# Down product of the experts in three f32r passes, in a Mamba-2 and expert layer on eight cores

## The chip, the cores and the metric

The kernel runs on the 8 cores of one Trainium2 chip. Each core computes 128 tokens of one batch row (4 rows of 256 tokens, two halves each) and works alone: nothing is exchanged between cores. The metric is the device time of the slowest core in microseconds (us), the median of several runs. "PE" is TensorE's matmuls, "DVE" VectorE, "ACT" ScalarE, "POOL" GpSimd, "SP" SyncE.

## The reference, cut to what matters

```python
xn = layernorm(x)                                   # mean and variance of a token
# branch 1: Mamba-2, then an MLP
xz = rmsnorm(xn, ln1) @ in_proj.T                   # z (2048), x|B|C (2048+128), dt (32)
xBC = silu(conv4(xz_xBC) + conv_b)                  # causal, four taps, per channel
h_t = exp(A*dt_t)*h_{t-1} + dt_t * x_t (outer) B_t ;  y_t = h_t C_t + D*x_t
x1 = xn + rmsnorm(y * silu(z), mnorm) @ out_proj.T
s  = x1 + (silu(gate)*up) @ mlp_out.T               # gate, up = rmsnorm(x1, ln2) @ mlp_in.T
# branch 2: top-2 of 8 experts (176 wide) and a shared one (352 wide)
hid = [w_e * silu(xn@wg_e.T) * (xn@wu_e.T) for e] + [silu(xn@sg.T) * (xn@su.T)]   # 1760 wide
g  = silu(hid @ down)                               # the down product
out = x + s * g
```

## The kernel before, in words

There is no loop over tiles: every engine has its program written out, one call of a small function after the other, and the order of these calls was set by hand or by a planner. The engines meet in semaphores alone. The eight PSUM banks are dealt out by `FILL_ORDER`: each entry (say `("x", 2)`) is one filling of a bank, `await_free` waits until the bank's earlier content was read, `is_full` and `is_free` mark a filling as written and as read.

Tokens come in two parts of 128, `PRE` (the half before) and `OWN`. `normalise` (DVE) makes means and variances, POOL raises the variance to the power -0.5 (`rstd`), DVE subtracts the mean and multiplies in one instruction per part (L436), and PE transposes the result (`xr`, four transposes, L1205). `WARM` is a number of matmuls on constants that PE runs before that. `place_xr` writes the transposed tokens `xrT`.

The projection to x runs in units of 256 channels, 0 to 7, and a unit "bc". Units 2 to 7 (`X_SPLIT`) run as three passes in the type f32r: the weights are cut into a high part (`wx_hi`, rounded by ACT, L774) and a low part (`wx_lo`, the rest, POOL, L929), the tokens likewise (`xrT_hi`, ACT, and `xrT_lo`, POOL, L924), and PE sums high x high, high x low and low x high (L1038 to L1040). Other products are plain f32; a plain f32 matmul shows as two rows in the trace. The weights of x come in five transfers (`WX_CHUNKS`), units 2 and 3 in one.

Each unit goes through its taps (`first_tap` on ACT, `tap` on DVE, `add_last_tap` on POOL) and `silu_conv`. Then, for four quads q of channels: `transpose_x(q)` and `weigh_x(q)`; `scan` (DVE) and `weigh_decays` (POOL) build the decay matrices `m`; `carried(q)` and `heads_out(q)` (PE) give the two parts of y; `scale_carried` (DVE), `add_dx` (POOL) and `gated` (DVE) add them; `gate(q)` multiplies by silu(z). That last step runs on POOL for q = 0 to 2 and on DVE for q = 3, directly behind `gated(3)`: one line, L260, `g[:, q, :] * sz[:, q, :]`, both inputs in SBUF. `square` (ACT), `add_squares` (POOL), `fold_squares` (DVE) and `sum_squares` (PE) make the sum for the norm, `rstd_of_g` (POOL) its power, `scale_out` (ACT) puts `mnorm` into the weights of `project_out`, and `residual` (DVE) ends with x1.

The experts: `expert_block(b)` (PE) makes gate and up products of 352 columns, `gate_silu` (ACT) and `expert_hidden(b)` (DVE) the hidden values `h`, `hidden_t(n)` transposes them four tiles at a time on PE and copies them to `hT` on ACT (L744), and `experts_down` multiplies 14 tiles of `hT` with `wd_sb` in plain f32 (L1154). The MLP at the end (`mlp_in`, L1171 and L1174) is already in three f32r passes, with `high_part_mi` on ACT and `low_mi` on DVE (L565).

Of the kernel before, what the change touches and what calls it, by code (L numbers as in the profile page):

```python
# [12 lines left out]
P = 128  # L13
# [38 lines left out]
WX_CHUNKS = ((0,), (1, "bc"), (2, 3), (4, 5), (6, 7))  # L52
# [3 lines left out]
X_SPLIT = (2, 3, 4, 5, 6, 7)  # L56

# [20 lines left out]
def build(nc, x, wx, wgu, wz, wd, wo, mi, mo, pack_a_in, pack_b_in, pack_c_in, decay_rows, out):  # L78
    with ExitStack() as ctx:
        def sb(name, shape, dt=F32):  # L80
            return ctx.enter_context(nc.sbuf_tensor(name, shape, dt))
# [187 lines left out]
        def _(sp):  # L269
# [82 lines left out]
        def _(dve):  # L352
# [69 lines left out]
            def normalise():  # L422
# [923 lines left out]
```

## Time and profile before

| | us |
|---|---|
| median of 3 runs (lowest to highest) | 85.05 (84.77 to 85.33) |
| the profiled execution, its own time | 84.66 |
| its span, first to last instruction, slowest core | 82.8 |
| spans of the eight cores | 82.0 to 82.8 |
| PE busy | 78.1 |
| DVE, ACT, POOL busy | 57.5, 54.3, 43.7 |

The span of the profiled execution is 1.86 us shorter than its own time. The granted TensorE clock is 1.00 on all cores. Times of rows count from the start of the span; a busy share is a mean over all stages.

### The profile page before, as it was taken

Reading aid. Unit: us, or ns where it says so; the run is one execution under the profiler, and the core shown is the slowest. Engines: PE = TensorE matmul, PEld = TensorE weight load, DVE = VectorE, ACT = ScalarE, POOL = GpSimd, SP = SyncE. Lnnn points to the kernel's source line nnn. Section 1 sums busy time; section 2 is a strip of 40 time slices with the busy share of each in tenths; the row PEclk is TensorE's granted clock in tenths of the full one; section 3 lists DMA queues with packets and bytes.
Section 4 is the critical chain, followed back from the end, with each engine's and each line's share of the span. In section 5 each row is a group of like instructions: output and inputs, shape, how many; then the busy total and the mean of one; then the engine's idle time right before and its main releaser. Section 6 shows DMA issues by size and latency. Waiting matters only on the chain.

```text
span 82.8 us, 1592 instructions; the slowest of 8 cores (82.0 to 82.8 us)
## 1 busy us (share of the span) xinstructions
PE 78.1 (94%) x504; PEld 64.3 (78%) x504; DVE 57.5 (70%) x134; ACT 54.3 (66%) x125; POOL 43.7 (53%) x41
## 2 busy tenths in 40 slices
PE   5999997999999999999999999999999999999960
PEld 2336885999999666996989886598888888878950
DVE  0355735999799999979998999391544369943040
ACT  1436339959999899985897207999995077715300
POOL 1050508965853605980799789998970200970000
PEclk9999999999999999999999999999999999999999
DMA  0969999999937999999999999999999100000002
GB/s 8 262 159 273 282 317 343 318 349 313 350 143 230 210 282 245 253 210 337 402 335 352 337 344 359 301 337 349 352 333 400 44 0 0 4 8 0 0 0 63
DMA packets 4551, 19.04 MB, mean 230 GB/s; under 512 B 512, under 2 KB 1472, under 8 KB 3520
## 3 DMA queue, kind: packets, MB, share of 16 engines
q1 hardware_dynamic: 4160, 18.64, 71.6%
q10 hardware_dynamic: 384, 0.31, 1.2%
q8 instruction: 4, 0.07, 0.3%
q14 instruction: 3, 0.02, 0.1%
HBM read 18.79 MB, written 0.16 MB: 229 GB/s over the span
## 4 chain that ended last, share of the span: by engine, by line
PE 63%; DMA 10%; ACT 9%; DVE 7%; issue 3%; SPq 3%; ACTq 1%; DVEq 0%
PE bank L1078 15%; DMA wx_sb<-in_wx 10%; PE bank L1135 8%; PE bank L1154 7%; PE bank L1106 5%; PE bank L1116 5%; ACT acc L694 5%; PE bank L1171 5%; PE bank L1067 4%; PE bank L1190 4%; DVE acc L365 4%; PE bank L1090 3%; PE bank L1174 2%; ACT wx_hi L774 2%; PE bank L1126 2%
## 5 line engine op out<-in xcount | busy, mean ns | idle before, releaser
L365 DVE SCALAR_TENSOR_TENSOR acc<-bank,pack_b,acc 128x255 f32<-128x255 f32 (+2 forms) x36 | 15.0, 469 | 2.7 <-ACT acc L694 2.1
L1078 PE MATMUL bank<-wgu_sb,xr 128*128 128x352 f32 x40 | 12.7, 464 | 0.1
L920 POOL TENSOR_TENSOR acc<-acc,last_tap 128x506 f32<-128x506 f32 x6 | 7.6, 1266 | 9.2 <-DVE acc L365 9.2
L1078 PEld LDWEIGHTS bank<-wgu_sb,xr 128*128 128x128 f32 x40 | 7.3, 190 | 3.8 <-DVE acc L365 0.3
L935 POOL TENSOR_TENSOR m<-m,s_own 128x512 f32<-128x512 f32 x8 | 10.0, 1276 | 0.3 <-DVE m L381 0.3
L929 POOL TENSOR_TENSOR wx_lo<-wx_sb,wx_hi 128x512 fp32r<-128x512 f32 x6 | 7.6, 1290 | 4.8 <-ACT wx_hi L774 4.8
L381 DVE TENSOR_TENSOR_SCAN m<-m,bank 128x512 f32<-128x512 f32 x8 | 9.4, 1200 | 0.0
L694 ACT ACTIVATE acc<-bank,pack_b 128x256 f32<-128x256 f32 x16 | 9.0, 572 | 0.0
L1067 PEld LDWEIGHTS bank<-xrT,wz_sb 128*128 128x128 f32 x64 | 7.6, 192 | 0.4
L1067 PE MATMUL bank<-xrT,wz_sb 128*128 128x128 f32 x64 | 7.8, 275 | 0.0
L1135 PE MATMUL bank<-wo_sb,cp 128*128 128x256 f32 x32 | 7.6, 382 | 0.0
L1038 PE MATMUL bank<-xrT_hi,wx_hi 128*128 128x256 f32 x24 | 7.1, 295 | 0.6 <-POOL wx_lo L929 0.6
L1040 PE MATMUL bank<-xrT_hi,wx_lo 128*128 128x256 f32 x24 | 6.8, 282 | 0.0
L1039 PE MATMUL bank<-xrT_lo,wx_hi 128*128 128x256 f32 x24 | 6.7, 281 | 0.0
L733 ACT ACTIVATE wo_sb<-wo_sb,pack_c 128x256 f32<-128x256 f32 x16 | 6.7, 500 | 0.0
L716 ACT ACTIVATE wx_sb<-bank,factor 128x352 f32<-128x352 f32 x5 | 2.8, 552 | 5.9 <-PE bank L1078 5.8
L1196 PE MATMUL bank<-warm 128*128 128x512 bf16 x15 | 5.7, 547 | 1.0 <-POOL warm L951 1.0
L1154 PE MATMUL bank<-wd_sb,xsT 128*128 128x256 f32 (+1 forms) x28 | 6.5, 379 | 0.0
L1135 PEld LDWEIGHTS bank<-wo_sb,cp 128*128 128x128 f32 x32 | 5.8, 190 | 0.7
L697 ACT ACTIVATE last_tap<-bank,pack_b 128x253 f32<-128x253 f32 x12 | 5.9, 491 | 0.0
L1154 PEld LDWEIGHTS bank<-wd_sb,xsT 128*128 128x128 f32 (+1 forms) x28 | 5.2, 190 | 0.7
L1038 PEld LDWEIGHTS bank<-xrT_hi,wx_hi 128*128 128x128 f32 x24 | 4.5, 188 | 1.0 <-issue 0.8
(140 smaller groups left out, 172.8 us busy)
## 6 DMA issues: line engine op xcount, KB each, us to landing
wgu_sb<-in_wgu SPq DMA_DIRECT2D x5, 704.0 KB, 16.4
wz_sb<-in_wz SPq DMA_DIRECT2D x2, 1024.0 KB, 16.6
m<-decay_rows SPq DMA_DIRECT2D x2, 1024.0 KB, 11.1
wo_sb<-in_wo SPq DMA_DIRECT2D x2, 1024.0 KB, 21.0
mi_sb<-in_mi SPq DMA_DIRECT2D x2, 1024.0 KB, 29.4
wd_sb<-in_wd SPq DMA_DIRECT2D x2, 896.0 KB, 25.3
wx_sb<-in_wx SPq DMA_DIRECT2D x3, 512.0 KB, 9.7
cp<-decay_rows SPq DMA_DIRECT2D x2, 512.0 KB, 12.6
```

What stands on the lines that cost most here:

```text
L365: ins = dve.scalar_tensor_tensor(a, pb[:, jj * SEQ:jj * SEQ + SEQ - s], conv_w[:, tile, TAPS - 1 - s:TAPS - s], a, ALU.mult, ALU.add)
L381: made(dve.tensor_tensor_scan(place, place, bank[FILLS["eye"][0]][:, :], 0.0, ALU.mult, ALU.add), "scanned")
L694: ins = act.activation(conv_place(unit, jj), pb[:, jj * SEQ:jj * SEQ + SEQ], ACT.Identity, bias=conv_b[:, tile:tile + 1], scale=conv_w[:, ...
L920: made(pool.tensor_tensor(place, place, last_tap_place(unit)[:, :, TAPS - 1:SEQ], ALU.add), "last_tap_ready")
L929: pool.tensor_tensor(wx_lo[:, n, :], wx_sb[:, WX_AT[unit]:WX_AT[unit] + WX_SIZE[unit]], wx_hi[:, n, :].bitcast(F32), ALU.subtract).then_in ...
L935: made(pool.tensor_tensor(m[:, d, :, :], m[:, d, :, :], s_own[:].unsqueeze(1).to_broadcast([P, 4, P]), ALU.mult), "m_ready")
L1038: pe.matmul(pb[:, at], hi[:, k, cols], xrT_hi[:, k, :], start=(k == 0), stop=False)
L1040: ins = pe.matmul(pb[:, at], lo[:, k, cols], xrT_hi[:, k, :], start=False, stop=(k == KH - 1))
L1067: ins = pe.matmul(pb[:, n * P:n * P + P], wz_sb[:, k, j * P:j * P + P], xrT[:, k, P:SEQ], start=(k == 0), stop=(k == KH - 1))
L1078: ins = pe.matmul(pb[:, 0:BLK], xrawT[:, k, :], w[:, gu, k, :], start=(k == 0), stop=(k == KH - 1))
L1135: ins = pe.matmul(pb[:, 0:HID], g[:, q, n * P:n * P + P], wo_sb[:, j, :], start=(j == 0), stop=(j == CT - 1))
L1154: ins = pe.matmul(pb[:, 0:HID], hT[0:size, t, :], wd_sb[0:size, t, :], start=(t == 0), stop=(t == FT - 1))
```

## The change

1. The down product runs in three f32r passes. ACT rounds the hidden tiles to `hT_hi` as it copies them, DVE makes `hT_lo` (`low_hidden_t`, one input in PSUM, one in SBUF). The weights are split in four pieces of 4, 3, 4 and 3 tiles (`WD_PIECES`): the high part on ACT (`high_part_wd`), the low part on POOL (`low_part_wd`, both inputs in SBUF). `wd_hi` lies over the taps' buffer `acc`, `wd_lo` in `wd_sb`'s own place. 14 plain matmuls become 42.
2. `low_xr` and the low part of unit 2 move from POOL to DVE; unit 2 is a transfer of its own, units 3 to 5 are one.
3. The means are subtracted (DVE) between the variance and its power; after the power, DVE multiplies `PRE` and ACT multiplies `OWN`. The weighing of `wdg` goes from ACT to POOL.
4. `FILL_ORDER` and the order of calls on all engines and of the loads on SP are new.

```diff
-WX_CHUNKS = ((0,), (1, "bc"), (2, 3), (4, 5), (6, 7))
+WX_CHUNKS = ((0,), (1, "bc"), (2,), (3, 4, 5), (6, 7))
+WD_PIECES = ((0, 4), (4, 7), (7, 11), (11, FT))
...
+                for i in (PRE, OWN):
+                    made(dve.tensor_scalar(xr[:, i, :], x_sb[:, i, :], mean_var[:, i, 0:1], None, ALU.subtract), "centred")
                 reached(dve, "rstd_ready")
-                for i in (PRE, OWN):
-                    made(dve.tensor_scalar(xr[:, i, :], x_sb[:, i, :], mean_var[:, i, 0:1], rstd3[:, i:i + 1], ALU.subtract, ALU.mult), "normed")
+                reached(dve, "centred")
+                made(dve.tensor_scalar(xr[:, PRE, :], xr[:, PRE, :], rstd3[:, PRE:PRE + 1], None, ALU.mult), "normed")
...
+            def low_hidden_t(n):
+                reached(dve, f"ht_high{n}")
...
+                ins = dve.tensor_tensor(hT_lo[:, at, :], pb[:, 0:full * P].rearrange("p (m t) -> p m t", m=full), hT_hi[:, at, :].bitcast(F32), ALU.subtract)
...
+            def high_part_wd(n):
+                act.wait_ge(loaded_wd[2 * WD_PIECES[n][0] // FT], 16)
...
+                act.activation(wd_hi[:, tiles, :], wd_sb[:, tiles, :], ACT.Copy).then_inc(high_wd[n], 1)
...
+            def scale_own():
+                reached(act, "centred", 2)
+                reached(act, "rstd_ready")
+                made(act.activation(xr[:, OWN, :], xr[:, OWN, :], ACT.Copy, scale=rstd3[:, OWN:OWN + 1]), "own_normed")
...
             def mlp_silu(b):
...
+                await_full(act, "down")
...
+            def low_part_wd(n):
+                pool.wait_ge(high_wd[n], 1)
+                tiles = slice(*WD_PIECES[n])
+                pool.tensor_tensor(wd_lo[:, tiles, :], wd_sb[:, tiles, :], wd_hi[:, tiles, :].bitcast(F32), ALU.subtract).then_inc(split_wd[n], 1)
...
             def experts_down(tiles):
...
-                    ins = pe.matmul(pb[:, 0:HID], hT[0:size, t, :], wd_sb[0:size, t, :], start=(t == 0), stop=(t == FT - 1))
+                    pe.matmul(pb[:, 0:HID], hT_hi[0:size, t, :], wd_hi[0:size, t, :], start=(t == 0), stop=False)
+                    pe.matmul(pb[:, 0:HID], hT_hi[0:size, t, :], wd_lo[0:size, t, :], start=False, stop=False)
+                    ins = pe.matmul(pb[:, 0:HID], hT_lo[0:size, t, :], wd_hi[0:size, t, :], start=False, stop=(t == FT - 1))
```

In the new order PE runs, from quad 3's transposes on: `transpose_x(3)`, `carried(2)`, `hidden_t(0)`, `heads_out(2)`, `expert_block(3)`, `carried(3)`, `hidden_t(1)`, `project_out(0)`, `heads_out(3)`, `expert_block(4)`, `project_out(1)`, `hidden_t(2)`, `project_out(2)`, `hidden_t(3)`, the two halves of `project_out(3)` with `sum_squares` between them, tiles 0 to 3 of the down product, `transpose_x1`, tiles 4 to 6, `mlp_in(0, 0)`, tiles 7 to 13, and the rest of the MLP. ACT runs `square(2)`, `gate_silu(4)`, `square(3)`, `scale_out(2)`, `scale_out(3)`, `high_part_wd(1)`, `high_part_mi(0, 0)`, `high_part_wd(2)`, `high_part_wd(3)`, `hidden_t(2)`, `hidden_t(3)`.

The first place is DVE shortly after the tokens are transposed, from `negate_dt` on. Before:

```order
L466 SCALAR_TENSOR_TENSOR c_<-v 128x64
L470 TENSOR_SCALAR u<-e 128x64
L474 SCALAR_TENSOR_TENSOR c_<-u,e 128x64
L478 SCALAR_TENSOR_TENSOR c_<-e,c_ 128x64
L483 TENSOR_TENSOR c_<-c_,lnu 128x64
L487 SCALAR_TENSOR_TENSOR dt<-v,c_ 128x64
L492 SCALAR_TENSOR_TENSOR lnu<-dt,pack_b 128x64
```

The same place after the change:

```order
L492 TENSOR_SCALAR u<-e 128x64
L496 SCALAR_TENSOR_TENSOR c_<-u,e 128x64
L469 TENSOR_TENSOR xrT_lo<-xrT,xrT_hi 128x512
L534 MAX top<-score 128x8
L465 TENSOR_SCALAR xn<-x_sb,mean_var,rstd 128x256
L474 TENSOR_TENSOR wx_lo<-wx_sb,wx_hi 128x512
L538 MAX_INDEX top_i<-top,score 128x8
L539 TENSOR_SCALAR weights<-top 128x1
L500 SCALAR_TENSOR_TENSOR c_<-e,c_ 128x64
```

The two low parts now stand on DVE, ahead of the steps that end in dt.

The second place is POOL from its gates on, down to the power for the norm of g (`norms`). Before:

```order
L942 TENSOR_TENSOR cp<-cp,xsT 128x512 x2
L260 TENSOR_TENSOR cp<-cp,wz_sb 128x512
L935 TENSOR_TENSOR m<-m,s_own 128x512 x4
L942 TENSOR_TENSOR cp<-cp,xsT 128x512
L260 TENSOR_TENSOR cp<-cp,wz_sb 128x512 x2
L942 TENSOR_TENSOR cp<-cp,xsT 128x512
L948 TENSOR_TENSOR m<-m 128x512 x2
L961 TENSOR_TENSOR norms<-norms,power 128x1
```

After:

```order
L267 TENSOR_TENSOR cp<-cp,wz_sb 128x512 x2
L1013 TENSOR_TENSOR cp<-cp,xsT 128x512
L1006 TENSOR_TENSOR m<-m,s_own 128x512
L267 TENSOR_TENSOR cp<-cp,wz_sb 128x512
L1013 TENSOR_TENSOR cp<-cp,xsT 128x512
L1019 TENSOR_TENSOR m<-m 128x512
L1001 TENSOR_TENSOR wd_lo<-wd_sb,wd_hi 128x1024
L1019 TENSOR_TENSOR m<-m 128x512
L1001 TENSOR_TENSOR wd_lo<-wd_sb,wd_hi 128x768
L1032 TENSOR_TENSOR norms<-norms,power 128x1
```

Two of the four new pieces stand ahead of the power, the first directly behind `add_squares(1)`.

The third place is DVE in the same stretch, around its own gate (`cp<-cp,wz_sb`). Before:

```order
L411 TENSOR_TENSOR cp<-bank,cp 128x512
L400 SCALAR_TENSOR_TENSOR wx_sb<-bank,mask,wx_sb 128x176 x2
L403 SCALAR_TENSOR_TENSOR wx_sb<-bank,factor,wx_sb 128x176 x2
L411 TENSOR_TENSOR cp<-bank,cp 128x512
L417 TENSOR_TENSOR cp<-bank,cp 128x512 x2
L260 TENSOR_TENSOR cp<-cp,wz_sb 128x512
L548 TENSOR_TENSOR m<-m 128x256
```

After:

```order
L427 TENSOR_TENSOR cp<-bank,cp 128x512
L421 TENSOR_TENSOR cp<-bank,cp 128x512
L427 TENSOR_TENSOR cp<-bank,cp 128x512
L267 TENSOR_TENSOR cp<-cp,wz_sb 128x512
L410 SCALAR_TENSOR_TENSOR wx_sb<-bank,mask,sg 128x176 x2
L413 SCALAR_TENSOR_TENSOR wx_sb<-bank,factor,sg 128x176 x2
L569 TENSOR_TENSOR hT_54<-bank,hT_53 128x4x128
```

The gate now stands ahead of `expert_hidden(3)` and `expert_hidden(4)` instead of behind them.

## Rows read from the trace of the kernel before

**Rows 1.** The page's first and fourth part: engine busy time; chain that ended last.

```profile
PE 78.1 (94%) x504; PEld 64.3 (78%) x504; DVE 57.5 (70%) x134; ACT 54.3 (66%) x125; POOL 43.7 (53%) x41
...
PE 63%; DMA 10%; ACT 9%; DVE 7%; issue 3%; SPq 3%; ACTq 1%; DVEq 0%
```

**Rows 2.** Timeline, several engines, first 14 us: start, length, engine, line, tiles, idle before.

```profile
5.53 0.74 DVE L436 TENSOR_SCALAR xr<-x_sb,mean_var,rstd 128x256 f32<-128x256 f32 x2 [0.85 <-POOL rstd L957]
...
6.09 0.67 PE L1205 MATMUL bank<-pack_a,xr 128*128 128x128 f32 x4
...
11.72 0.63 ACT L774 ACTIVATE wx_hi<-wx_sb 128x512 fp32r<-128x512 f32 x1 [1.48 <-DMA wx_sb<-in_wx]
...
12.43 1.27 POOL L929 TENSOR_TENSOR wx_lo<-wx_sb,wx_hi 128x512 fp32r<-128x512 f32 x1 [3.07 <-ACT wx_hi L774]
...
8.19 4.56 PE L1046 MATMUL bank<-xrT,wx_sb 128*128 128x256 f32 x20
...
13.94 0.36 PE L1038 MATMUL bank<-xrT_hi,wx_hi 128*128 128x256 f32 x1 [0.60 <-POOL wx_lo L929]
```

**Rows 3.** Windows view, 8 to 12 us: busy per engine, then clock, DMA share, GB/s.

```profile
8.00:12.00 4.00, 4.00 (x22) 3.56 (x22) 2.32 (x9) 1.07 (x5) 1.27 (x1) 1.00 1.01 300
```

**Rows 4.** Timeline of PE, 23 to 25 us and 61 to 64 us.

```profile
23.14 0.36 PE L1038 MATMUL bank<-xrT_hi,wx_hi 128*128 128x256 f32 x1
...
24.66 1.95 PE L1067 MATMUL bank<-xrT,wz_sb 128*128 128x128 f32 x16
...
61.31 1.89 PE L1154 MATMUL bank<-wd_sb,xsT 128*128 128x256 f32 x8
63.03 1.03 PE L1135 MATMUL bank<-wo_sb,cp 128*128 128x256 f32 x4
```

**Rows 5.** Timeline of PE, 43.9 to 56 us.

```profile
43.93 1.04 PE L1090 MATMUL bank<-pack_a,xsT 128*128 128x128 f32 x8
44.81 0.60 PE L1126 MATMUL bank<-pack_a,wx_sb 128*128 128x128 f32 x4
45.24 1.06 PE L1106 MATMUL bank<-s_pre,x_state 128*128 128x128 f32 x8
46.23 1.09 PE L1116 MATMUL bank<-m,xdt 128*64 128x128 f32 x16
...
48.69 4.90 PE L1078 MATMUL bank<-wgu_sb,xr 128*128 128x352 f32 x16
53.51 1.97 PE L1116 MATMUL bank<-m,xdt 128*64 128x128 f32 x32
55.41 0.66 PE L1126 MATMUL bank<-pack_a,wx_sb 128*128 128x128 f32 x4
```

**Rows 6.** Timeline of DVE and POOL, 58.6 to 61.7 us, one instruction per row.

```profile
58.76 0.69 DVE L417 TENSOR_TENSOR cp<-bank,cp 128x512 f32<-128x512 f32 x1 [2.62 <-POOL cp L942]
59.49 1.02 DVE L260 TENSOR_TENSOR cp<-cp,wz_sb 128x512 f32<-128x512 f32 x1
...
58.69 1.28 POOL L948 TENSOR_TENSOR m<-m 128x512 f32<-128x512 f32 x1
...
60.11 1.53 POOL L948 TENSOR_TENSOR m<-m 128x512 f32<-128x512 f32 x1
```

**Rows 7.** Timeline of POOL, ACT and DVE: pace of their long instructions, and two powers.

```profile
49.53 3.73 POOL L935 TENSOR_TENSOR m<-m,s_own 128x512 f32<-128x512 f32 x3 [0.33 <-DVE m L381]
...
64.68 0.55 POOL L961 TENSOR_TENSOR norms<-norms,power 128x1 f32<-128x1 f32 x1 [3.04 <-DVE norms L552]
70.31 1.46 POOL L965 TENSOR_TENSOR norms<-norms,power 128x1 f32<-128x1 f32 x1 [5.08 <-DVE norms L582]
...
53.37 3.29 ACT L733 ACTIVATE wo_sb<-wo_sb,pack_c 128x256 f32<-128x256 f32 x8
...
67.08 1.99 ACT L828 ACTIVATE mi_hi<-mi_sb 128x1024 fp32r<-128x1024 f32 x2
...
67.81 2.35 DVE L565 TENSOR_TENSOR mi_lo<-mi_sb,mi_hi 128x1024 fp32r<-128x1024 f32 x2
...
70.14 2.40 DVE L565 TENSOR_TENSOR mi_lo<-mi_sb,mi_hi 128x1024 fp32r<-128x1024 f32 x2
```

**Rows 8.** Groups by line and form: count, busy us, mean ns of one, idle before.

```profile
L388 DVE TENSOR_TENSOR x_state<-bank,w_dt 128x512 f32<-128x512 f32 x4 | 2.7, 682 | 0.4 <-PE bank L1090 0.4
...
L559 DVE SCALAR_TENSOR_TENSOR x_state<-bank,norms,xn 128x256 f32<-128x256 f32 x1 | 0.5, 483 | 0.8 <-PE bank L1135 0.8
...
L738 ACT ACTIVATE m<-cp 128x512 f32<-128x512 f32 x4 | 2.5, 624 | 0.0
```

More of the change, by code:

```diff
@@ L206, in build @@
         decays_in = [sem(f"decays_in{n}") for n in range(2)]
+        high_wd, split_wd = ([sem(f"{n}_wd{k}") for k in range(len(WD_PIECES))] for n in ("high", "split"))
         high_mi = [sem(f"high_mi{n}") for n in range(MBLK)]
@@ L394, in expert_hidden @@
                 await_read(dve, ("g", b))
+                for unit in {0: (0,), 1: (0, 1), 2: (1, "bc"), 3: ("bc", 2), 4: (2,)}[b]:
+                    await_full(dve, ("x", unit))
                 reached(dve, "comb_ready" if b < NE // 2 else "factor_step")
@@ L657, in _ @@
-            gated(0)
-            scan(4)
-            gated(1)
-            scan(5)
-            scan(6)
-            scan(7)
-            scale_carried(2)
+            scale_carried(1)
+            weigh_x(2)
+            gated(0)
+            gated(1)
+            scale_carried(2)
+            weigh_x(3)
+            scan(7)
+            expert_hidden(2)
+            gated(2)
+            scale_carried(3)
+            gated(3)
             expert_hidden(3)
             expert_hidden(4)
-            scale_carried(3)
@@ L667, in _ @@
-            gated(2)
-            gated(3)
+            low_hidden_t(0)
+            fold_squares(3)
             fold_squares(0)
-            fold_squares(3)
+            low_hidden_t(1)
             variance_g()
+            low_mi(0, 0)
             residual()
+            low_hidden_t(2)
             place_x1()
-            low_mi(0, 0)
+            variance_1()
+            low_hidden_t(3)
             low_mi(0, 1)
-            variance_1()
             low_mi(1, 0)
@@ L883, in _ @@
             silu_z(2)
-            scale_x(1)
             scale_x(2)
-            hidden_t(0)
-            gate_silu(4)
-            square(0)
             scale_x(3)
-            gate_silu(3)
-            hidden_t(1)
             scale_out(0)
             scale_out(1)
+            square(0)
+            gate_silu(3)
             square(1)
+            hidden_t(0)
+            high_part_wd(0)
+            hidden_t(1)
+            square(2)
+            gate_silu(4)
+            square(3)
             scale_out(2)
-            square(2)
@@ L897, in _ @@
             scale_out(3)
+            high_part_wd(1)
+            high_part_mi(0, 0)
+            high_part_wd(2)
+            high_part_wd(3)
+            hidden_t(2)
             hidden_t(3)
-            hidden_t(2)
-            square(3)
-            high_part_mi(0, 0)
             place_x1()
+            square_x1()
+            high_part_mi(1, 0)
             high_part_mi(0, 1)
-            high_part_mi(1, 0)
-            square_x1()
+            high_part_mi(1, 1)
             silu_experts()
-            high_part_mi(1, 1)
@@ L908, in _ @@
             mlp_silu(0)
+            mlp_hidden_t(0)
             mlp_silu(1)
-            mlp_hidden_t(0)
             mlp_hidden_t(1)
@@ L995, in _ @@
             gate(pool, 0)
-            weigh_decays(4)
-            weigh_decays(5)
-            weigh_decays(6)
+            gate(pool, 1)
+            add_dx(2)
             weigh_decays(7)
-            add_dx(2)
-            gate(pool, 1)
             gate(pool, 2)
@@ L1004, in _ @@
             add_squares(1)
+            low_part_wd(0)
             add_squares(2)
+            low_part_wd(1)
             rstd_of_g()
+            low_part_wd(2)
+            low_part_wd(3)
             rstd_of_1()
@@ L1253, in _ @@
             project_out(3, range(2, 4))
+            experts_down(range(0, 4))
+            transpose_x1()
             experts_down(range(4, 7))
-            transpose_x1()
+            mlp_in(0, 0, ("mg", 0))
             experts_down(range(7, FT))
-            mlp_in(0, 0, ("mg", 0))
             mlp_in(0, 1, ("mu", 0))
```

254 lines of the change are left out of this document (143 added, 111 removed).

## The prediction

> **What bounds the kernel now.** I read the page's busy times first, then the chain of waits, then PE's timeline from end to end. PE is busy for 78.1 of 82.8 us and makes 63% of the chain [rows 1]. From 8.19 us on it runs through with one clear hole, 0.60 us at 13.34, where unit 2 waits for its low part on POOL [rows 2]. So PE's own work sets the time, and another engine matters only where PE comes to wait for it. That makes two questions: how much shorter PE's work becomes, and whether the new helpers on ACT, POOL and DVE let PE wait near the end.
>
> **PE's work.** Plain f32 runs four tiles of the down product in 63.03 - 61.31 = 1.72 us, 0.43 each; twelve f32r passes of the same width take 24.66 - 23.14 = 1.52 us, 0.127 each [rows 4]. Fourteen tiles cost 14 x 0.43 = 6.02 us now and 42 x 0.127 = 5.33 after, so 0.7 us go. The 1.52 us hold the start-up of a group; twelve passes without it would be nearer 1.44 (an estimate: the start-up taken as the 0.08 by which the first row of rows 4, 0.36, is longer than the usual 0.28 of a pass), 0.12 each, and then 1.0 us go. I take 0.85.
>
> **The start.** The multiplication after the power starts at 5.53 and the transposes at 6.09 [rows 2]. The first half is ready at the same time as before, since DVE does one instruction of the same size after the power; the second comes about 0.3 us earlier (the two took 0.74), which the four transposes (0.67) use for 0.1 at most. Bounds 0 to 0.3; I take 0.1. The subtractions themselves lie in the 0.85 us in which DVE waits for POOL's power.
>
> **Unit 2.** ACT waits 1.48 us for the transfer of units 2 and 3, to 11.72 [rows 2]. Unit 2 alone is 256 KB less, at 300 GB/s [rows 3] 0.87 us, so it lands near 10.85. High part 0.63, then the low part on DVE instead of POOL: half of a 1024-column piece, 1.17 to 1.2 [rows 7], so 0.6 against 1.27. The unit could start near 12.2. But it now stands directly behind units 0 and 1, ahead of "bc" and the cumulative sums, so PE is there at 8.1 + 2 x 1.76 = 11.6 (20 rows in 4.4 us). The hole is still about 0.5. I take a gain of 0.1, with bounds of 0.6 (hole gone) and a loss of 0.3. The first expert block now comes ahead of unit 3 and waits for its own weights; I count nothing for it, with 0 to 0.5 as bounds. Behind the two low parts on DVE stand the steps to dt; the three passes of unit 2 cover them.
>
> **The end: what is new beside PE.** ACT rounds 3584 columns of weights, at 0.95 per 1024 [rows 7] 3.3 us. POOL makes the low parts at 1.24 per 512 [rows 7], 8.7 us. DVE makes four low parts of hidden tiles from PSUM, at 0.6 to 0.68 per 512 [rows 8] some 2.3 us. All three engines have that much idle time in the last 30 us, so by volume it is hidden. What isn't free is the order, and one more thing.
>
> **VectorE and GpSimd lock each other out.** In rows 6 DVE asks for its gate (both inputs in SBUF) at 59.49, while POOL is in an instruction that began at 58.69 and takes 1.28. DVE's gate takes 1.02 instead of some 0.6 (half of a 1024-column piece [rows 7]) and ends at 60.51; POOL's next instruction, due at 59.97, takes until 61.64. `gated` just before, with one input in PSUM, ran its normal 0.69 beside the same POOL instruction. The power at 70.31 took 1.46, beside two long DVE instructions with both inputs in SBUF, where the other took 0.55 [rows 7]. So a DVE instruction with two SBUF inputs waits for the end of POOL's instruction, and the other way round. The Trainium skill (SBUF — State Buffer, section "Who interferes with whom") says the same as a rule: such an instruction and a GpSimd instruction that reads SBUF share a read port, and whichever comes second blocks until the first has finished. By that rule, which the trace's 1.02 agrees with, the sum is the one below; were the two only slowed by sharing, the gate would cost 1.0 and the sum would be that of the first rival.
>
> **The new pieces meet the gate.** POOL's instructions were 1.3 us at most; `low_part_wd(0)` is 2 x 1.24 to 2 x 1.28, 2.5 us. I count from the start of quad 3's transposes on PE.
> - PE: transposes 0.88, carried 0.99, hidden 0.43, heads 0.95, an expert block 2.41, carried 0.99, hidden 0.43 [rows 5], project_out 1.72 (the same shape as the four tiles in rows 4), heads 0.95: 9.75. Add 0.2 for the drain and 0.73 from `gated(3)` to the gate's request [rows 6]: 10.7.
> - POOL: DVE ends two `weigh_x` and `gated(0)` at 1.65 (three of 0.6, begun 0.25 before zero, and 0.1), then POOL runs seven instructions back to back, gates 0 and 1, add_dx 2, weigh_decays 7, gate 2, add_dx 3, add_squares 1, at 1.24: 10.3. `low_part_wd(0)` starts there; its high part is ready, as ACT does it over a microsecond earlier.
>
> So the long piece begins 0.4 us ahead of the request and holds DVE until 12.85; the gate ends at 13.4 instead of 11.25.
>
> What is queued behind it: on DVE `expert_hidden(3)` and `(4)`, 1.25 us; on ACT `square(3)`, and behind that `scale_out(2)` and `(3)`.
> - PE comes to `hidden_t(2)` at 9.75 + 2.41 + 1.72 = 13.9, and needs both hidden blocks: 14.7. Wait 0.8.
> - ACT: square 0.5, eight scales 3.2 [rows 7, 8]. `scale_out(2)` ends at 15.7; PE wants `project_out(2)` at 15.15. Wait 0.5.
> - `scale_out(3)` ends at 17.2, the high part of piece 1 at 17.95, POOL's low part (1.9) at 19.85. Only behind it stands the power for g, and DVE's `low_mi(0, 0)`, ready at 19.05, takes the port first: 1.2. Power 0.5, residual 0.5 [rows 7, 8]: 22.1. PE has then done project_out 2 and 3, sum_squares and tiles 0 to 3 by 21.2. Wait 0.9.
>
> Together 2.2 us. Later pieces and `low_mi` alternate in the same way up to the MLP; PE's other work covers them, or, if `low_mi(1, 1)` comes behind POOL's last products, `mlp_hidden_t(0)` waits up to 0.7 more. I take 0.
>
> **The sum.** -0.85 - 0.1 - 0.1 + 2.2 = +1.15 us on the profiled execution's 84.66, so 85.8; its runs' median is 0.39 higher, so the forecast is 86.2, within 85.5 to 87.
>
> **The rivals.**
> - *The gate slips in before the piece.* The margin is 0.4 us after some ten microseconds of counting on two engines. If DVE's scans are late by over half a microsecond, or wd's high part comes over a microsecond late, POOL is still in `add_squares(1)` when DVE asks, and DVE goes next, as in rows 6. The waits of 0.8 and 0.5 go, the last shrinks to about 0.5 (low_part_wd(1) at 12.9 on, power and low_mi in its way). Sum -1.05 + 0.5 = -0.55: 84.5. For it speaks that POOL's chain starts from DVE, which is dense there; against it that every count above put POOL first.
> - *All of it is hidden.* The low parts come early enough that PE meets no wait, and unit 2's hole goes as well: -1.0 - 0.1 - 0.5 = -1.6: 83.5. For it speaks that ACT and POOL have the time by volume; against it rows 6 and that the power for g now stands behind piece 1, which stands behind all of `scale_out`.
> - *The low parts are the bound.* POOL's four pieces with DVE's four low_mi pieces in alternation, 8.7 + 4.7 us, run from 10.3 to beyond the point where PE wants tiles 11 to 13, and the MLP waits for the last low_mi: +2.5, 87.6. It decides from the point at which piece 1 starts after 18.
>
> **How the numbers follow.** Forecast 0.46, gate slips in 0.26, all hidden 0.20, low parts bound 0.08. About 1% is what a measurement here can tell from no change, 84.2 to 85.9. Faster: all hidden and a quarter of the second, 0.27. Same: the rest of the second and the lower end of the forecast, 0.27. Slower: 0.46. The range has to reach to the all-hidden case, since both signs hold much of the chance: 83.6 to 87.0. The forecast's own range is 85.5 to 87.
>
> **What would show it.** In the profile after: POOL's first `wd_lo` piece runs when DVE's gate is asked for, and the gate's row is over 2 us long (step right), or it is 0.6 to 1.1 us (first or second rival). PE has holes ahead of `hidden_t(2)`, `project_out(2)` and `transpose_x1` of 0.8, 0.5 and 0.9. Passes of the down product pace at 0.12 to 0.13. The hole ahead of unit 2 is 0.3 to 0.6. I am wrong if PE has no hole over 0.3 us after 50 us, or if the early part, which I count as nearly even, moved by over half a microsecond: a late transfer of the first expert block's weights would do that.

## The result and the profile after

The changed kernel takes 87.31 us (86.96 to 87.85, 4 runs), the kernel before 85.19 us beside it (84.77 to 87.36, 4 runs). The ratio is 1.0275, with an interval of 1.0225 to 1.0325: slower by 2.3 us, where 1.15 had been forecast. The profiled execution took 86.96 us (before 84.66); its cores span 83.3 83.7 83.5 83.8 83.8 83.8 84.3 85.0 us (before 82.0 to 82.8). Core 7 stands out by 0.7 us, and that is the first thing to explain. (Ratios leave out single executions in which one half of the cores was over 1% longer than the other at a lower clock, or that lay over 1.5% above the fastest of their kernel, among them one of before here, at 87.36 us, and six of the twelve of the run with the gate first below.)

The page of the changed kernel, busy times and the chain, against [rows 1]:

```profile
PE 77.9 (92%) x518; PEld 63.9 (75%) x518; DVE 61.3 (72%) x142; ACT 57.9 (68%) x128; POOL 51.0 (60%) x45
...
PE 54%; ACT 12%; DMA 11%; issue 6%; DVE 5%; POOL 3%; SPq 3%; ACTq 1%; DVEq 0%
```

PE's busy time is about the same and its share of the chain fell from 63% to 54%. So the 2.3 us are waits of PE, not work.

**The start and unit 2**, timeline of core 7, against [rows 2]:

```profile
5.63 0.35 DVE L448 TENSOR_SCALAR xr<-xr,rstd 128x256 f32<-128x256 f32 x1 [0.35 <-POOL rstd L1028]
...
6.13 0.63 PE L1283 MATMUL bank<-pack_a,xr 128*128 128x128 f32 x4 [0.32 <-DVE xr L448]
...
10.28 0.63 ACT L828 ACTIVATE wx_hi<-wx_sb 128x512 fp32r<-128x512 f32 x1 [1.10 <-DMA wx_sb<-in_wx]
...
10.95 0.69 DVE L474 TENSOR_TENSOR wx_lo<-wx_sb,wx_hi 128x512 fp32r<-128x512 f32 x1 [0.26 <-ACT wx_hi L828]
...
11.89 0.36 PE L1112 MATMUL bank<-xrT_hi,wx_hi 128*128 128x256 f32 x1
```

The transposes start at 6.13, as before (6.09): the start gains nothing. Unit 2 starts at 11.89 instead of 13.94, but it now stands ahead of "bc" and the sums, so this alone is no gain. From the first matmul of unit 0 to that of unit 2 the eight cores take 3.35 to 3.79 us, so the hole is 0 to 0.44 us, 0.34 here.

**The gate and the piece**, DVE, POOL and ACT of core 7, against [rows 6]:

```profile
57.11 2.45 DVE L267 TENSOR_TENSOR cp<-cp,wz_sb 128x512 f32<-128x512 f32 x1
...
56.66 2.36 POOL L1001 TENSOR_TENSOR wd_lo<-wd_sb,wd_hi 128x1024 fp32r<-128x1024 f32 x1
58.97 1.73 POOL L1019 TENSOR_TENSOR m<-m 128x512 f32<-128x512 f32 x1
...
59.59 0.63 ACT L781 ACTIVATE m<-cp 128x512 f32<-128x512 f32 x1 [1.35 <-DVE cp L267]
60.13 3.29 ACT L776 ACTIVATE wo_sb<-wo_sb,pack_c 128x256 f32<-128x256 f32 x8
```

The piece of low parts begins 0.45 us ahead of the gate, and the gate takes 2.45 us (2.44 to 2.77 on all eight cores). Behind it everything comes as it was drawn up: `square(3)`, then `scale_out`.

**What PE then waits for**, timeline of PE, and what stands ahead of the power, against [rows 5, 7]:

```profile
60.40 0.79 PE L1200 MATMUL bank<-pack_a,wx_sb 128*128 128x128 f32 x4
61.93 1.97 PE L1209 MATMUL bank<-wo_sb,cp 128*128 128x256 f32 x8 [0.74 <-issue]
...
68.17 0.44 PE L1240 MATMUL bank<-pack_a,x_state 128*128 128x128 f32 x2 [0.46 <-DVE x_state L596]
...
64.24 1.81 POOL L1001 TENSOR_TENSOR wd_lo<-wd_sb,wd_hi 128x768 fp32r<-128x768 f32 x1 [3.54 <-ACT wd_hi L799]
66.01 1.53 POOL L1032 TENSOR_TENSOR norms<-norms,power 128x1 f32<-128x1 f32 x1
...
65.43 1.71 DVE L602 TENSOR_TENSOR mi_lo<-mi_sb,mi_hi 128x1024 fp32r<-128x1024 f32 x1
```

`hidden_t(2)` and the step to `project_out(2)` take 61.93 - 60.40 = 1.53 us instead of 0.43, `transpose_x1` comes 0.62 late: 1.7 us in the three places named ahead, where 2.2 were forecast. The power takes 1.53 us beside `low_mi(0, 0)`. The passes of the down product pace at 0.12 us.

**What was not forecast**, PE and SP's queue of core 7:

```profile
37.40 1.09 PE L1190 MATMUL bank<-m,xdt 128*64 128x128 f32 x16
39.64 1.58 PE L1141 MATMUL bank<-xrT,wz_sb 128*128 128x128 f32 x12 [1.15 <-issue]
...
21.54 0.81 SPq L296 DMA_DIRECT2D m<-decay_rows  x2
22.38 0.56 SPq L287 DMA_DIRECT2D wz_sb<-in_wz  x1
```

The issue of that load on core 7, with its KB and the us to landing, in the changed kernel and then with the load one place earlier in the queue (the first experiment below):

```profile
wz_sb<-in_wz SPq DMA_DIRECT2D x1, 1024.0 KB, 17.2
...
wz_sb<-in_wz SPq DMA_DIRECT2D x1, 1024.0 KB, 8.5
```

PE waits ahead of `gate_z(2)` for the second half of z's weights: from the start of the step before to its own start 2.24 us pass on core 7 and 1.02 to 1.03 on the cores that don't wait, so the wait is 1.22 us. That load was issued at about 7 us before; now it stands in SP's queue behind both loads of the decay rows, which wait until ACT's queue has written these rows out, so it is issued at 22.38 and lands 17.2 us later, at 39.6 (13.1 to 17.2 us after its issue, by core). The wait is 1.22 us on core 7, 0.35 on core 6 and none on the others. In the other executions other cores are the slowest (0 and 3, or 6, at 85.1 to 85.8 us); these have no trace, so that it was the same wait there is likely but not shown. As the metric is the slowest core, one such core is enough.

A second wait not forecast: `transpose_x(0)` stands 0.26 to 0.61 us by core for the SiLU of unit 1 on ACT. A third, shorter: the first expert block's weights came 0.5 us late on core 5 and 0.2 on cores 2 and 6.

### The profile page after: what moved, and what is told of

Its sections match the earlier page's. It is cut to its first block, busy times and chain, and to the rows that moved or that the text cites. A ratio compares the mean times of both kernels' runs of the same rounds, so it can differ in the third digit from the quotient of the medians.

```text
span 85.0 us, 1651 instructions; the slowest of 8 cores (83.3 to 85.0 us)
## 1 busy us (share of the span) xinstructions
PE 77.9 (92%) x518; PEld 63.9 (75%) x518; DVE 61.3 (72%) x142; ACT 57.9 (68%) x128; POOL 51.0 (60%) x45
## 4 chain that ended last, share of the span: by engine, by line
PE 54%; ACT 12%; DMA 11%; issue 6%; DVE 5%; POOL 3%; SPq 3%; ACTq 1%; DVEq 0%
DMA wx_sb<-in_wx 11%; PE bank L1152 9%; PE bank L1141 7%; PE bank L1190 5%; PE bank L1164 5%; PE bank L1249 4%; PE bank L1180 4%; PE bank L1268 4%; ACT wo_sb L776 3%; DVE cp L267 3%; PE bank L1252 2%; POOL wd_lo L1001 2%; PE bank L1209 2%; PE bank L1112 2%; ACT acc L737 2%
## 5 line engine op out<-in xcount | busy, mean ns | idle before, releaser
L995 POOL TENSOR_TENSOR wx_lo<-wx_sb,wx_hi 128x512 fp32r<-128x512 f32 x5 | 6.3, 1274 | 9.3 <-ACT wx_hi L828 9.3
L1001 POOL TENSOR_TENSOR wd_lo<-wd_sb,wd_hi 128x1024 fp32r<-128x1024 f32 (+1 forms) x4 | 8.4, 2104 | 3.5 <-ACT wd_hi L799 3.5
L602 DVE TENSOR_TENSOR mi_lo<-mi_sb,mi_hi 128x1024 fp32r<-128x1024 f32 x4 | 5.5, 1422 | 1.1 <-ACT mi_hi L882 1.1
L1013 POOL TENSOR_TENSOR cp<-cp,xsT 128x512 f32<-128x512 f32 x4 | 5.1, 1277 | 1.9 <-DVE cp L421 1.9
L765 ACT ACTIVATE xsT<-xsT,pack_c 128x128 f32<-128x128 f32 x16 | 4.9, 402 | 1.3 <-PE bank L1164 1.3
```

Source lines behind the costliest of these rows:

```text
L1001: pool.tensor_tensor(wd_lo[:, tiles, :], wd_sb[:, tiles, :], wd_hi[:, tiles, :].bitcast(F32), ALU.subtract).then_inc(split_wd[n], 1)
```

## The experiments

Ratios are to the kernel before, run in turns with each kernel on one chip (its median 84.9 to 85.2 us there).

### The two causes, one by one

Theory A: the blocked gate and the late half of z's weights, adding up. Theory B: only the port, or only the order of loads. The edits, to SP's order and to `low_part_wd`:

```diff
 load_decays(0)
+load_wz(1)
 load_decays(1)
-load_wz(1)
...
 def low_part_wd(n):
+    if n == 0:
+        reached(pool, "last_g_ready")
     pool.wait_ge(high_wd[n], 1)
```

z early alone: 

> The changed kernel with one load moved: the second half of z's weights goes ahead of the second half of the decays on SP's queue instead of behind it. Theory A (late weights: the slowest cores wait 1.15 and 0.28 us for these weights ahead of gate_z(2), and that is what I left out): the holes go, the two slowest cores come down to the others' 83.3 to 83.8 us, the time falls by 0.8 to 1.2 us to 86.1 to 86.5, ratio to the kernel before 1.013 to 1.018. Theory B (the port alone: the whole loss is the blocked gate): the time stays within 0.3 us of 87.3, ratio 1.024 to 1.031.

Measured: 86.49 us, 1.0160 (1.0099 to 1.0221). The wait ahead of `gate_z(2)` is gone on all eight cores, and the gate still takes 2.44 to 2.68 us. The load is issued no sooner (22.03 us on core 7, against 22.38), but it now goes ahead of one of the two 1 MB decay loads and lands 8.5 to 11.3 us after its issue, not 13.1 to 17.2. So what counted was its place among the transfers, not the time of its issue.

Gate first alone: 

> The changed kernel with POOL's first piece of wd's low part made to wait until DVE's gate of quad 3 is done, so that the gate never meets it. Theory A (blocked gate and late weights each cost about a microsecond): the gate's row falls from 2.45 to 0.6 us, the holes ahead of hidden_t(2) and project_out(2) go (0.2 and 0.9), the one ahead of transpose_x1 stays between 0 and 0.7; the time falls by 1.0 to 1.5 us to 85.8 to 86.3, ratio 1.009 to 1.015, and the slowest core still waits for z's weights. Theory B (the port alone): the time falls by 2 us or more, ratio 1.00 to 1.004. A third theory, that the piece is needed so early that delaying it costs as much as it saves, gives a ratio of 1.024 or more and PE waits ahead of the down product.

Measured: 1.0073 (1.0031 to 1.0114), 85.46 us as the median of the executions that count. Timeline of core 2, DVE's gate, POOL's piece behind it, and PE at z:

```profile
57.75 0.69 DVE L267 TENSOR_TENSOR cp<-cp,wz_sb 128x512 f32<-128x512 f32 x1
...
58.52 2.37 POOL L1003 TENSOR_TENSOR wd_lo<-wd_sb,wd_hi 128x1024 fp32r<-128x1024 f32 x1 [1.17 <-DVE cp L267]
...
40.28 3.81 PE L1143 MATMUL bank<-xrT,wz_sb 128*128 128x128 f32 x32 [1.70 <-issue]
```

The same gate takes 0.69 us once the piece waits for it, and the wait for z is there on cores 2, 3 and 0 (1.70, 0.87 and 0.54 us).

Both: 

> Both edits of the other two runs at once: the load of z's second half ahead of the second decays, and POOL's first piece behind DVE's gate. Theory A: the two gains add, 2.0 to 2.6 us, time 84.7 to 85.3, ratio 0.994 to 1.003: about what the kernel before takes. Theory B: no more than the second edit alone.

Measured: 84.75 us, 0.9991 (0.9958 to 1.0024). One by one the repairs gain 1.2% (z) and 2.0% (gate), both together 2.8%: within the intervals the two add up, and Theory B falls. Taken in a chain, z first, the shares are 1.2% for z and 1.7% for the gate; gate first, 2.0% and 0.8%.

The dose, the piece in instructions of 512 columns, nothing else: 

> The changed kernel with POOL's low parts of wd written as instructions of 512 columns (two tiles) instead of up to 1024; the same work in more and shorter instructions. The port theory: DVE's gate waits only for the end of a 512-column instruction, its row falls from 2.45 to 1.0 to 1.5 us, and the time falls by 0.6 to 1.1 us, ratio 1.015 to 1.021. If the gate were slowed by sharing the port with POOL's work, not by one instruction, its row would stay above 2 us and the time would not move.

Measured: 86.43 us, 1.0174 (1.0122 to 1.0226). DVE and POOL of core 4:

```profile
56.87 1.38 DVE L267 TENSOR_TENSOR cp<-cp,wz_sb 128x512 f32<-128x512 f32 x1
...
56.42 2.97 POOL L1003 TENSOR_TENSOR wd_lo<-wd_sb,wd_hi 128x512 fp32r<-128x512 f32 x2
```

DVE asks inside the first of two 1.25 us instructions, gets the port between them, and the second waits for DVE. So a blocked instruction waits for the rest of one instruction, not for the queue behind it. This is the rule that the prediction took from the Trainium skill (SBUF — State Buffer, "Who interferes with whom"): whichever comes second blocks until the first has finished. The 2.45 and the 1.38 us agree with it.

The traces give the gate's price a second time. From the last quads' transposes to the first hidden transposes of the MLP PE takes 30.9 us in the changed kernel and with z early, 30.25 with the shorter instructions and 29.4 with both repairs, nearly the same on all cores: 1.5 us for the gate.

### Where the gain of the shorter product went

With both repaired the kernel is equal to the one before, although the product is shorter. First, the same kernel with a plain f32 product:

```diff
-high_part_wd(0..3), low_part_wd(0..3), low_hidden_t(0..3)
-pe.matmul(pb, hT_hi, wd_hi); (hT_hi, wd_lo); (hT_lo, wd_hi)
+pe.matmul(pb, hT, wd_sb)
```

> The changed program with z's second half loaded early, but with the down product in plain f32 as before: no high and low parts of its weights and hidden tiles. It measures what the product in three passes is worth when nothing is late, against the run with both repairs (84.75 us, 0.9991). Theory A: the product takes 6.0 instead of 5.0 us, the wait of 0.2 to 0.4 ahead of transpose_x1 goes with the low parts: 0.6 to 0.8 us longer than with both repairs, 1.005 to 1.010 of the kernel before; the gate's row is 0.6 to 1.1 us. Rival (the shorter product is given back in full by the work beside it): 0.997 to 1.003.

Measured: 85.91 us, 1.0104 (1.0077 to 1.0131). So the three passes give 1.0104 - 0.9991 = 1.1%, 0.96 us, and the rest of the change, above all the new order of work, costs 1.0%. The two kernels ran on two chips, but the stretch of the traces named above says the same of the product: 30.4 us with plain f32, 29.4 with both repairs. Of the rest, PE is 1.2 us behind the kernel before where the MLP begins (median of the cores, profiled executions), and 0.9 of that is there once `carried(2)`, `hidden_t(0)` and `heads_out(1)` are done, at 47.6 us against 46.7; from 26 us to `carried(2)` PE has no hole. So about three quarters are lost in the first 26 us, and the rest shows as no single hole. The next run gives unit 2 its old place on PE:

```diff
 project_x(1)
+project_x("bc")
+cumulate()
 project_x(2)
-cumulate()
-project_x("bc")
```

> The changed program with both repairs, and on TensorE unit bc and the cumulative sums ahead of unit 2, as they stood in the kernel before; nothing else moves. Theory C in its simple form (each hole is worth its length): the hole ahead of unit 2, 0.2 to 1.2 us by core, goes: 0.992 to 0.996 of the kernel before. Theory E (up to the first transposes of x the new order is bound by ScalarE, which works without a pause from 15.6 to 28 us): TensorE comes sooner to the transposes and waits there for unit 1's SiLU by as much more: 0.998 to 1.002.

Measured: 85.03 us, 0.9980 (0.9945 to 1.0016), no different. The hole ahead of unit 2 is gone, but `cumulate` now waits up to 0.73 us for DVE's steps to dt, and `transpose_x(0)` still waits for ACT, 0.46 us on core 7. The ratio is the one of theory E, but the trace doesn't show its mechanism: PE comes to the transposes no sooner (`gate_z(1)` starts at 20.6 to 21.2 us, with both repairs at 20.2 to 21.3), and the wait for ACT is 0.22 us or less on the other seven cores. What gave the hole back is `cumulate`'s wait, which had not been foreseen.

### Three reorderings that made it worse

All on top of both repairs. ACT's order at unit 1's SiLU; ACT's order at `scale_out`; both, with `residual` ahead of `low_mi(0, 0)`:

```diff
-first_tap(3)
 high_part_wx(5)
 silu_conv(1)
+first_tap(3)
...
 scale_out(2)
+high_part_wd(1)
 scale_out(3)
-high_part_wd(1)
```

> Both repairs, and on ScalarE the order high part of unit 5, SiLU of unit 1, first tap of unit 3 instead of first tap of unit 3, high part, SiLU. What is open: the product is 1.0 us shorter on TensorE with both repairs, yet the kernel is no faster than the one before, so the gain has gone into other waits. Theory C (it went into small waits of TensorE, the largest 0.4 to 0.6 us ahead of the first transposes of x, for unit 1's SiLU): that wait goes, SiLU ends about 1 us sooner, 0.993 to 0.997 of the kernel before. Theory D (VectorE's taps are as tight as TensorE there): unit 3's taps begin 0.9 us later on VectorE and a later wait takes the gain back, 0.998 to 1.002.

Measured: 94.61 us (94.06 to 95.36). The SiLU came in time, but unit 5 uses the PSUM bank of unit 3, and waited 1.1 to 1.6 us by core for unit 3's taps, which now came later: theory D, larger than expected. In the profiled execution the six cores at full clock took 83.2 to 84.7 us; on the two others the clock fell behind that hole, which makes the 92 us of that execution (last section). The same happened to two to six cores in every execution.

> Both repairs, and on ScalarE the high part of the down weights' second piece ahead of scale_out(3) instead of behind it. Theory C: GpSimd makes that low part about 1.2 us sooner (59.9 or 60.5 on instead of 61.6), the power for g comes as soon as the variance is there, and the wait ahead of transpose_x1 falls from 0.2 to 0.4 to under 0.1: 0.995 to 0.999 of the kernel before. Rival: scale_out(3) ends 0.8 us later, at about 61.5, and project_out(3) now waits as long as transpose_x1 did: 0.998 to 1.002.

Measured: 86.36 us, 1.0125 (1.0079 to 1.0171). Timeline of core 0, DVE's folds, POOL's piece and PE behind them:

```profile
59.52 4.01 DVE L585 TENSOR_TENSOR m<-m 128x256 f32<-128x256 f32 x4
...
61.06 1.87 POOL L1003 TENSOR_TENSOR wd_lo<-wd_sb,wd_hi 128x768 fp32r<-128x768 f32 x1
...
63.68 0.58 PE L1220 MATMUL bank<-ones,m 128*128 128x1 f32 x4 [0.37 <-DVE m L585]
```

Neither theory: the piece now meets `fold_squares`, which takes 4.01 us instead of 2.38, and `sum_squares` waits. The lock had only changed its partner. That explains 0.5 us (29.9 us instead of 29.4 from the last quads' transposes to the MLP); the rest of the 1.3% lies ahead of them, where the edit changes nothing, and its cause stays open.

> Both repairs with both reorderings of ScalarE, and on VectorE the residual ahead of low_mi(0, 0). Theory C: the gains add up, 0.988 to 0.994 of the kernel before, with no wait of TensorE over 0.35 us between unit 2 and the MLP except that of unit 2. Rival: low_mi(0, 0) comes later and the first MLP product waits for it by 0.3 to 0.6 us, 0.994 to 0.999.

Measured: 95.31 us, 1.1190: the first of these waits again, and the low clock on six cores in the profiled execution. On core 3, at full clock, the first MLP product waited 0.70 us, as its rival had it.

### The product in the old order

The old order costs 1.0% less, so the product was put there: tiles 8 to 13 alone. That ACT and POOL have no room for more is a judgement; more tiles were not tried.

```diff
 fold_squares(3)
+low_part_wd(0)
 variance_g()
+low_hidden_t(2)
 residual()
+low_hidden_t(3)
...
 square(3)
+high_part_wd(0)
+high_part_wd(1)
...
 rstd_of_g()
+low_part_wd(1)
```

> The kernel before with its own order of work, and only tiles 8 to 13 of the down product in three f32r passes, in places where the engines were idle: ScalarE rounds these 1536 columns of weights ahead of its first part of the MLP weights, VectorE makes the low part of tiles 8 to 10 behind the folds and those of the hidden tiles around the residual, GpSimd that of tiles 11 to 13 behind the power for g. Theory C (the three passes are worth their TensorE time, and the order of the rest costs the change the same): six tiles at 0.43 - 0.36 = 0.07 each, 0.4 us less, 0.993 to 0.998 of the kernel before. Rival (low parts beside the old order meet locks too): the power for g or tile 8 waits by 0.3 to 0.6 us, 0.999 to 1.004.

Measured: 85.84 us, 1.0111 (1.0049 to 1.0172), a miss. Four cores took 82.2 to 82.4 us, four 83.1 to 83.6. POOL's power took 2.59 us on three of the slow ones (0, 4 and 6) and 1.45 to 1.46 on the other five; core 7, slow with 1.45, lost its time at the start, not here. POOL's power for the last norm on core 0, then on core 1:

```profile
70.08 2.59 POOL L1013 TENSOR_TENSOR norms<-norms,power 128x1 f32<-128x1 f32 x1 [3.31 <-DVE norms L608]
...
70.12 1.45 POOL L1013 TENSOR_TENSOR norms<-norms,power 128x1 f32<-128x1 f32 x1 [3.31 <-DVE norms L608]
```

On core 1 POOL gets the port between DVE's two next low parts, on core 0 only behind both, and the MLP waits 0.85 us. (The expectation of the next run counts four such cores; there are three.) Two ways of settling who goes first followed; DVE waits for the power ahead of `low_mi(1, 0)`, with six tiles and, as a control, without:

```diff
 variance_1()
+reached(dve, "rstd1_ready")
 low_mi(1, 0)
```

> The kernel before with tiles 8 to 13 of the down product in three passes, as in the run before this one, and one wait more: VectorE takes low_mi(1, 0) only when GpSimd has made the power for the last mean square. In that run the power took 1.45 us on four cores (82.2 to 82.4 us) and 2.59 us on four others (83.1 to 83.6 us), where two low parts of the MLP weights took the port ahead of it. Theory (that lock is why it was 1.1% slower): the power takes about 0.55 us on every core, the MLP's wait of about 0.85 us goes on those four, all cores come to 82.0 to 82.5 us: 0.994 to 0.999 of the kernel before. Rival (the six tiles cost time elsewhere): 1.003 to 1.010.

> The kernel before with that wait alone, no three passes in the down product: the control. The power falls from 1.45 to about 0.55 us, but TensorE does not wait for it there: 0.997 to 1.002 of the kernel before.

Measured: 1.0152 (1.0116 to 1.0187) and 1.0077 (1.0041 to 1.0114), both misses. DVE and POOL of core 0 in the control:

```profile
70.73 3.43 DVE L565 TENSOR_TENSOR mi_lo<-mi_sb,mi_hi 128x1024 fp32r<-128x1024 f32 x2 [0.66 <-POOL norms L966]
...
70.16 0.54 POOL L966 TENSOR_TENSOR norms<-norms,power 128x1 f32<-128x1 f32 x1 [5.08 <-DVE norms L582]
...
71.48 1.59 POOL L973 TENSOR_TENSOR x_state<-x_state,x_sb 128x256 f32<-128x256 f32 x1
```

The power falls to 0.54 us, and DVE's wait lets POOL's next two products take the port, one ahead of each low part: the two take 3.43 us instead of 2.4. The same wait ahead of `low_mi(1, 1)` instead:

> The old order with tiles 8 to 13 of the down product in three passes, and VectorE waits for the last power one step later than in the last run with it: ahead of low_mi(1, 1) instead of low_mi(1, 0). There the wait ahead of low_mi(1, 0) made the power 0.54 us, but then low_mi(1, 1) met GpSimd's next instruction and the MLP waited 0.5 us at two places. Now the power should take 1.45 us, once behind low_mi(1, 0), on every core, as on the four good cores of the first run with six tiles (82.2 to 82.4 us): all cores 82.0 to 82.5 us, 0.994 to 1.000 of the kernel before. Rival: low_mi(1, 1) and GpSimd's two last products meet on the port, and the MLP waits again: 1.004 to 1.012.

Measured: 1.0062 (1.0033 to 1.0090), the rival: `low_mi(1, 1)` takes 1.75 us beside the same product. The wait ahead of `low_mi(1, 0)` was run also with units 2 and 3 as transfers of their own, unit 3's ahead of that of units 6 and 7: 1.0123 (1.0084 to 1.0162) where 0.989 to 0.995 had been expected, a miss too, 0.3% below the 1.0152 and within the intervals. With the wait ahead of `low_mi(1, 1)` and the transfers of units 2 and 3 apart:

```diff
-WX_CHUNKS = ((0,), (1, "bc"), (2, 3), (4, 5), (6, 7))
+WX_CHUNKS = ((0,), (1, "bc"), (2,), (3,), (4, 5), (6, 7))   # loaded 0 1 2 5 3 4
```

> The same, and units 2 and 3 of x's weights in transfers of their own, that of units 6 and 7 between them. With that of unit 3 first, the hole ahead of unit 2 was gone, but ScalarE stood 1.7 us at the high part of unit 7, whose transfer now landed at 13.1 us, and TensorE had a hole of 0.7 us ahead of unit 7 instead. With units 6 and 7 first, both should be there in time: 0.2 to 0.6 us less than the other kernel of this call, 0.988 to 0.996 of the kernel before. Rival: unit 3 or VectorE's steps to dt take it back, the same as the other kernel.

Measured: 84.99 us, 1.0009 (0.9978 to 1.0039): the transfers of their own are worth 0.5%, about the width of the two intervals. Last, the power is moved out of the way, with no wait added:

```diff
 place_x1()
+square_x1()
 high_part_mi(0, 1)
 high_part_mi(1, 0)
-square_x1()
...
 low_mi(0, 0)
+variance_1()
 low_mi(0, 1)
-variance_1()
```

> The old order, tiles 8 to 13 of the down product in three passes, units 2 and 3 as transfers of their own, and the last power taken out of the way: ScalarE squares x1 ahead of its next parts of the MLP weights, VectorE makes the variance ahead of low_mi(0, 1), and no wait is added to VectorE. The power then has until about 71 us even if two low parts of 1.2 us take the port ahead of it. Theory: the waits of 0.4 us that the MLP had in the last run go and no core falls into the lock: 0.4 to 0.6 us less than there (84.99 us, 1.0009), 0.992 to 0.997 of the kernel before. Rival: GpSimd's last two products now meet low_mi(1, 0) or (1, 1) and the MLP waits again: 0.998 to 1.005.

> The same without the three passes: the control that says what six tiles in three passes are worth beside the old order. By TensorE's time they are worth 0.27 us, 0.3%: 0.996 to 1.000 of the kernel before (the separate transfer of unit 2 gives 0.2 to 0.5 us), 0.2 to 0.4% above the other kernel of this call.

Measured: 84.31 us, **0.9925 (0.9893 to 0.9957)**, and without the product 84.53 us, 0.9964 (0.9937 to 0.9992). This version beats both kernels. The power still loses the port once, on every core (1.45 to 1.46 us); core 4:

```profile
69.22 1.46 POOL L1014 TENSOR_TENSOR norms<-norms,power 128x1 f32<-128x1 f32 x1 [2.17 <-DVE norms L609]
...
69.06 4.03 DVE L592 TENSOR_TENSOR mi_lo<-mi_sb,mi_hi 128x1024 fp32r<-128x1024 f32 x3
```

It ends at 70.7 us, when nothing waits for it. Six tiles in three passes are worth 0.3% by the two medians and 0.4% by the two ratios, no more than their intervals, so this gain is not shown; PE's own time for the product, start to start, is 5.58 against 5.86 us.

## Why the prediction was wrong

The sign was right, the size was half, and the time lay above the range. The runs split the 2.75% into four parts, each the difference between two neighbours in a chain of kernels, so that they add up by construction and the share of the gate and of z depends a little on the order: product -1.1% (both repaired against plain f32), order of the rest +1.0% (plain f32 against before), gate +1.7% (z early against both), z +1.2% (the change against z early). With 84.9 us for 100% that is -0.96, +0.88, +1.43 and +0.98 us. That the sign came out right is in part luck: a gate counted 0.8 too high stood in for two losses of 0.9 and 1.0 us that the sum did not hold.

- *The down product, -0.85:* right in kind; it is 0.96, near the upper bound of 1.0.
- *The start, -0.1:* nothing. The first half decides, and it starts when it did.
- *Unit 2, -0.1, and the first expert block, 0:* in the changed kernel's trace the hole ahead of unit 2 is 0 to 0.44 us, where 0.3 to 0.6 were reckoned, and the block's weights are up to 0.5 late, the bound that was given. In the traces with both repairs and with the plain product the hole is 1.2 to 1.3 us on core 2, the slowest core of both, which is outside the bound. Here the first step failed: "the early part, which I count as nearly even". By the control the rest of the change costs 0.88 us, about three quarters of it in this part, and the waits that the traces show there are these and the 0.26 to 0.61 at `transpose_x(0)`, which the sum did not have. ACT works there from 15.6 to 28 us with no pause over 0.29 us, and its order had been changed.
- *The blocked gate, +2.2:* the mechanism came on every core as worked out from [rows 5 to 7], with 0.45 us of margin for the 0.4 forecast. The size, the second miss, was 1.4 by the runs (1.5 by the traces) and 1.7 by the trace's three waits (0.35, 0.75 and 0.62 for 0.8, 0.5 and 0.9). Counted from the start of quad 3's transposes, here 46.2, each step came within 0.3 us of the count: the gate ends at 59.56 (46.2 + 13.4 = 59.6), PE comes to `hidden_t(2)` at 60.40 instead of 60.1, and `transpose_x1` starts at 68.17 instead of 68.3. Small slips of two engines against each other make the difference. By the runs it is less again, as 0.2 to 0.35 us ahead of `transpose_x1` stay when the gate is free.
- *The missing term, +0.98:* the prediction never priced the move of `load_wz(1)` in SP's queue. It named a late transfer of the first expert block's weights as what would prove it wrong; the late transfer was another one. It could have been foreseen: the diff shows the load behind two loads that wait for ACT's queue, the trace of before has the first of them at 22.1 to 23.1 us by core, and there a half of z took 16.6 us in the median. That gives 39.2, and PE came to `gate_z(2)` at 37.8 to 38.4 us on the cores that didn't wait.

What stays open is what in the early part makes up the rest of the 0.88 us; the run with unit 2 in its old place shows that the hole ahead of that unit alone does not.

## What to carry to other kernels

Price a reordered list of transfers load by load: what goes ahead of it in its queue and how long that takes, when it can now be issued, and when its reader comes; on eight cores one late core is the time. A long POOL instruction beside DVE instructions with two SBUF inputs is a lock whose price is the rest of that instruction and the delay of all that is queued behind the blocked one, and moving it mostly finds it a new partner, as in five runs here: move the one that others wait for so early that it may lose once (the power, 1.46 us, at no cost). A wait that settles the order lets the next instruction in the other queue through as well.

## What the runs showed of the hardware

**The clock.** In the run with `silu_conv(1)` early and in that with all three reorderings, TensorE had a hole of 1.1 to 1.6 us by core ahead of unit 5. Windows view of the latter, core 0 (busy time of PE, PEld, DVE, ACT and POOL, then granted clock, DMA share, GB/s):

```profile
20.00:24.00 4.00, 3.36 (x30) 3.12 (x29) 1.96 (x6) 3.80 (x9) 2.50 (x2) 1.00 0.99 339
24.00:28.00 4.00, 3.07 (x18) 2.54 (x19) 4.00 (x10) 3.10 (x9) 2.51 (x2) 1.00 1.04 303
28.00:32.00 4.00, 4.00 (x23) 3.12 (x22) 3.73 (x9) 3.38 (x10) 2.55 (x2) 0.91 0.96 307
32.00:36.00 4.00, 4.00 (x22) 3.10 (x21) 3.23 (x4) 3.30 (x8) 3.98 (x4) 0.81 1.05 233
```

On core 0 the hole ends at 24.9 us, PE then works without a pause, and between 30.0 and 30.5 us the granted clock falls from 1.00 (2.4 GHz) to 0.81, which is neither 2.4 nor 1.2 GHz; it stays there to the end: 92.8 us on this core, 84.8 on core 3, which had a hole as long (1.54 us) and kept 1.00. So the lost clock costs some 8 us. The runs don't show what decides between the cores: in the profiled execution with `silu_conv(1)` early the clock fell on cores 4 and 5, with holes of 1.22 and 1.06 us, and stayed on cores 2 and 3, with 1.57 and 1.58. It fell mostly on neighbours (0 and 1, 2 and 3, and so on), on two to six cores in every execution of these two kernels. A hole of 1.70 us at `gate_z(2)`, in the run with the gate first, cost core 2 no clock in the profiled execution; in four other executions of that kernel one to three cores had a mean granted clock of 0.905 to 0.98, and no trace shows when it fell.

**A load behind others in its queue.** z's second half, 1 MB, issued at about the same time, landed 13.1 to 17.2 us later behind both 1 MB loads of the decay rows and 8.5 to 11.3 us later behind one. The 17.2 us are no oddity of these rows: in the kernel before the same load, issued at about 7 us, took 17.9 on core 6.
